# Cross-attention and expert feed-forward on one core: the loops over pairs of heads written out on all five engines

**Profile.** The page is one execution under the profiler, slowest core; times in us unless marked ns, Lnnn a source line. Parts: engine busy times, 40 slices in busy tenths (PEclk is TensorE's granted clock), DMA queues, the critical chain, the costliest instruction groups (busy, mean ns, idle before and its releaser), DMA issues.

```text
span 1277.2 us, 30811 instructions
## 1 busy us (share of the span) xinstructions
PE 1143.4 (90%) x10820; PEld 422.4 (33%) x10820; DVE 1081.8 (85%) x1254; ACT 1014.0 (79%) x1885; POOL 174.0 (14%) x230
## 2 busy tenths in 40 slices
PE   2878889999998999899999989998999998968997
PEld 1445322222222222222222222222222222433776
DVE  8777799999998999899899989998999992035997
ACT  1573678999997999799889989998999999766442
POOL 5445300000000000000000000000000000002886
PEclk9786899999998999899999999999999999979999
DMA  6322201010101010101010101011110241002100
GB/s 172 112 77 67 56 16 42 16 41 16 42 16 43 16 42 16 43 16 43 19 40 18 54 25 34 25 33 28 31 35 23 63 60 38 1 1 91 69 24 17
DMA packets 40437, 51.72 MB, mean 40 GB/s; under 512 B 15499, under 2 KB 29957, under 8 KB 40159
## 3 DMA queue, kind: packets, MB, share of 16 engines
q1 hardware_dynamic: 39335, 49.62, 14.4%
q10 hardware_dynamic: 952, 0.07, 0.1%
HBM read 38.93 MB, written 10.74 MB: 39 GB/s over the span
## 4 chain that ended last, share of the span: by engine, by line
PE 40%; DVE 34%; issue 10%; ACT 7%; SPq 3%; POOL 3%; DMA 2%; ACTq 0%; DVEq 0%; POOLq 0%
DVE space L924 28%; PE AC L1287 17%; PE PS L1274 11%; PE PS L1195 6%; ACT probs L740 4%; POOL probs L582 3%; DVE k_op L1081 2%; DMA k_parts<-space 2%; SPq L328 1%; PE PS L1412 1%; SPq L340 1%; ACT q_exp L709 1%; PE PS L1162 1%; PE PS L1438 1%; SPq L330 1%
## 5 line engine op out<-in xcount | busy, mean ns | idle before, releaser
L740 ACT ACTIVATE probs<-PS 128x512 f32<-128x512 f32 x1600 | 865.4, 595 | 102.3 <-PE PS L1274 71.7
L924 DVE TENSOR_REDUCE space<-PS 128x2 f32<-128x1024 f32 x780 | 861.0, 1174 | 58.7 <-PE PS L1195 57.8
L1287 PE MATMUL AC<-probs,v_head 128*32 128x256 f32 x6400 | 512.2, 394 | 2.4 <-ACT probs L740 0.6
L1274 PE MATMUL PS<-q_exp,k_op 64*128 64x512 bf16 x1600 | 314.3, 389 | 49.6 <-ACT q_exp L709 16.4
L1195 PE MATMUL PS<-k_op,q_max 64*128 64x512 bf16 (+1 forms) x1560 | 294.3, 375 | 12.1 <-DVE space L924 11.8
L1287 PEld LDWEIGHTS AC<-probs,v_head 128*32 128x32 f32 x6400 | 128.3, 108 | 245.6 <-issue 134.4
L1274 PEld LDWEIGHTS PS<-q_exp,k_op 64*128 64x128 bf16 x1600 | 76.8, 92 | 397.0 <-ACT probs L740 348.5
L542 POOL TENSOR_TENSOR mparts<-negmax,zero 128x8 bf16<-128x8 f32 x15 | 3.4, 229 | 725.1 <-DVE negmax L932 725.1
L1195 PEld LDWEIGHTS PS<-k_op,q_max 64*128 64x128 bf16 x1560 | 77.4, 93 | 65.9 <-DVE space L924 29.5
L582 POOL TENSOR_TENSOR probs<-k_op 128x512 f32<-128x512 f32 x64 | 79.7, 1277 | 130.7 <-ACT k_op L781 129.5
L1081 DVE TENSOR_TENSOR k_op<-PS,space 128x1024 f32<-128x1024 f32 x64 | 74.4, 1217 | 12.6 <-PE PS L1426 9.4
(11 more groups left out here) (207 smaller groups left out, 492.1 us busy)
## 6 DMA issues: line engine op xcount, KB each, us to landing
k_op<-k_parts SPq DMA_DIRECT2D x30, 312.0 KB
k_op<-k_parts SPq DMA_DIRECT2D x30, 192.0 KB
k_parts<-space SPq DMA_DIRECT2D x36, 128.0 KB, 2.4
k_op<-k_parts SPq DMA_DIRECT2D x30, 96.0 KB
v_all<-la_parts SPq DMA_DIRECT2D x24, 96.0 KB
space<-lb_parts SPq DMA_DIRECT2D x16, 128.0 KB, 7.2
q_parts<-space SPq DMA_DIRECT2D x7, 256.0 KB, 3.0
q_max<-q_parts SPq DMA_DIRECT2D x32, 56.0 KB
```

What stands on the lines that cost most here:

```text
L740: s.activation(probs[:, j % PR, hf * HALF:(hf + 1) * HALF], ST[:, ring(j, hf) % 3, :], ACT.Exp).then_inc(exp_done, 1)
L924: v.tensor_reduce(blockmax_v[par][:, c, kb, :], MU[:, u % 2 * 2:u % 2 * 2 + 2, 0:w], axis=AX.X, op=ALU.max).then_inc(mx_done, 1)
L1274: p.matmul(ST[:, ring(j, hf) % 3, :], k_op[par][rows, j * 128:(j + 1) * 128], q_exp[par][rows, :], start=True, stop=True).then_inc(st_done, 1)
L1287: ins = p.matmul(AC[32 * q:32 * q + VW, c0:c1], v_head[par][:, j, :], probs[:, j % PR, hf * HALF + c0:hf * HALF + c1], start=(k == 0 and p ...
```

**Starting point.**

- device time, median of 3 runs: 1279.53 us (1278.93 to 1280.51)
- the profiled execution: time, span: 1279.3 us, 1277.2 us
- granted PE clock, mean over the span: 0.962
- busy: PE, DVE, ACT: 1143.4 us (90%), 1081.8 us (85%), 1014.0 us (79%)
- busy: POOL: 174.0 us (14%)
- chain that ended last: PE 40%, DVE 34%, issue 10%, ACT 7%
- instructions executed: 30811

**Computes.**

```python
def _L0_xattn_ref(x, xf, q_w, q_b, k_w, k_b, v_w, v_b, ln_g, ln_b, tln_g, tln_b):
    H = 16
    dh = D // H
    xn = _layernorm(x, ln_g, ln_b)
    xfn = _layernorm(xf, tln_g, tln_b)
    q = (xn @ q_w + q_b).reshape(B, T, H, dh)
    k = (xfn @ k_w + k_b).reshape(B, N, H, dh)
    v = (xfn @ v_w + v_b).reshape(B, N, H, dh)
    att = jnp.einsum('bthd,bnhd->btnh', q, k) / np.float32(np.sqrt(dh))
    w = jax.nn.softmax(att, axis=2)
    y = jnp.einsum('btnh,bnhd->bthd', w, v).reshape(B, T, D)
    return y
...
x = x + _L0_xattn_ref(_layernorm(x, axis=-1), ctx_768, ...)
x = x + _L0_ffn_ref(_layernorm(x, axis=-1), ...)   # 8 experts, the best 2 of each token
```

**Change tried.** Each of the five hardware loops over pairs of heads becomes a Python loop, so that its body is written out 7, 6, 6, 7 and 6 times in the instruction streams of SP, POOL, ACT, DVE and PE. The jump back at the end of each pass goes away, head numbers become constants, and so do the values of the waits and the DMA addresses. No arithmetic, tile, wait or order of work is changed. `isinstance(h, int)` in the helpers, which picks the form of an address, is now true everywhere.

```diff
@@ -381,7 +381,7 @@
-            with sp.Fori(0, H // 2 - 1) as i:
+            for i in range(0, H // 2 - 1):
                 head_loads(i * 2, 0, True)
                 store_sums(i * 2, 0)
                 head_loads(i * 2 + 1, 1, True)
@@ -565,7 +565,7 @@
-            with pool.Fori(0, H // 2 - 2) as i:
+            for i in range(0, H // 2 - 2):
                 head(i * 2, 0, True)
                 head(i * 2 + 1, 1, True)
@@ -742,7 +742,7 @@
             head(0, 0, True, carried=False)
             head(1, 1, True)
-            with act.Fori(1, H // 2 - 1) as i:
+            for i in range(1, H // 2 - 1):
                 head(i * 2, 0, True)
                 head(i * 2 + 1, 1, True)
@@ -964,7 +964,7 @@
-            with dve.Fori(0, H // 2 - 1) as i:
+            for i in range(0, H // 2 - 1):
                 head(0, i * 2, True)
                 head(1, i * 2 + 1, True)
@@ -1371,7 +1371,7 @@
             head(0, 0, True, True, begun=0, carried=False)
             head(1, 1, True, True)
-            with pe.Fori(1, H // 2 - 1) as i:
+            for i in range(1, H // 2 - 1):
                 head(0, i * 2, True, True)
                 head(1, i * 2 + 1, True, True)
```

**Outcome.** Faster: a run takes 2.3% less time than it did.

The kernel with the loops written out takes 1251.24 us (median of 4 runs, 1248.72 to 1252.93), against 1280.02 us for the kernel before in its 4 runs. The ratio is 0.977, with a 95% interval of 0.9746 to 0.9794. The two profiled executions took 1279.3 and 1252.93 us, so 26.4 us are what the two traces can explain; the remaining 2.4 us of the medians' 28.8 are within the spread of the runs. That spread goes with the granted PE clock: of 12 later launches of the kernel before, the quickest took 1272.82 us at a mean clock of 0.969 and the longest 1283.88 us at 0.957.

What follows compares the result with a forecast made beforehand. The prediction took PE, DVE and ACT, all nearly full and in lock step inside the loops, to bound the kernel. From 1279.5 us it took 18.8 for jumps and 1 for register work: 1259.7 us, between 1254 and 1266.

Steps and rivals of the forecast that it cites:

- The main cause: At PE's 5 jumps back between pairs of heads: each costs 3.75 us, and writing out returns all 18.8 us.
- The mis-sized term: Waits on constants need no register work: a tenth of the gap 59.51 against 60.18 us, about 1 us over 12 heads.
- The jumps of DVE and ACT hide in PE's pause: At the boundary of a pair, DVE and ACT jump back too, hidden in PE's pause of 2.9 us.
- Against a slower kernel: Straight code running its instruction supply dry, 3.75 us in each of 12 heads, would give about 1305.7 us; chance of slower 0.03.
- the 0.9 us beyond the pause: After each jump back, the price above PE's pause: 0.9 us, taken as refilling the pipeline between PE, DVE and ACT.

**Why the prediction was right about the jumps and wrong about the size.**

**The main cause, right.** The kernel gained because five jumps back of the loops, 18.8 us, and the register work of their waits, 7.7 us, went away; the rest of the 28.8 us between the medians is spread of the runs. Each engine had a loop over pairs of heads, and at each of 5 jumps back PE stood still for 2.9 us (14.3 us in all) while DVE and ACT waited for it. The prediction took the whole price of a jump from the trace: ACT copies the maxima once a head, and this mark came 63.9 us after the one before where a jump lay between, 60.18 us where none did, so 3.75 us for a jump and 18.8 us in all. As a mean of five jumps that held: with PE alone put back into its loop the intervals were 63.46 and 59.71 us, again 3.75 us, and the kernel took 1272.3 us instead of 1251.2. With all loops kept but four of five jumps taken away, one interval of 64.95 us was left among others of 60.09 on the mean, and the kernel took 1264.7 us. Written out, the intervals from head 1 to head 13 are 59.51 or 59.52 us.

**The mis-sized term.** The prediction saw that waits on constants need no register work, and that the one interval in which PE and ACT were already written out lasted 59.51 us against 60.18 in the loop. It then counted only a tenth of that gap, 1 us over 12 heads, with no row to say why. All of the gap came back: about 0.66 us a head, 26.5 us between the first of these marks at 204 us and the last at 1064 us, less 18.8 for the jumps, 7.7 us in all. This is the step that failed; with it in full the sum would have been 1279.5 - 18.8 - 7.9 = 1252.8 us, and the profiled execution took 1252.93. The medians lie 2.4 us further apart than the profiled executions, within the spread of the runs.

**Where the register work was paid.** Not on DVE, the fullest engine of a head: with DVE alone looped, all intervals stayed at 59.51 or 59.52 us, and the interval of 59.51 us that the prediction read in the kernel before had DVE, SP and POOL in their loops too. ACT alone looped gives 59.94 us and PE alone 59.71, 0.42 and 0.2 us a head, together nearly the 0.66. In its long run of 44 reductions DVE took 48.99 us before and 48.92 after; its waits for PE around the end of a head fell from 2.64 to 2.06 us. So the register work is seen in the waits of engines for each other and not in the unbroken run. Why DVE's costs nothing at the end of a head either, where ACT's and PE's are paid, no run shows.

**"The jumps of DVE and ACT hide in PE's pause" was right for ACT, and beside the point for DVE.** ACT alone looped pauses 5 times for 1.7 us and pays 1.1 us each. PE alone looped pays 3.75 us a jump, as much as all five engines together, so ACT's 1.1 us hid behind PE's; with PE alone written out they came to light, and the kernel took 1264.8 us: 15 us of the 29 are PE's alone, and the rest needs ACT too. DVE's jump costs nothing over one pair of heads (216 instructions in the trace). Over three pairs (644) it costs a pause of 2.10 us, and 3.13 us in the interval.

**Against a slower kernel.** The prediction argued that the longer program would not run its instruction supply dry, since instructions already came from memory inside the loop. That was right: the instruction queue brought 0.95 MB in 600 us before and 0.79 after, and no interval of the straight code from head 1 on is over 59.52 us. What costs is to leave the straight order: with DVE looped over one pair its instruction queue brought 21 packets, against 26 for straight code and 32 for a loop over three pairs, and only the last pauses. The bodies whose jumps paused have 644 instructions on DVE, 514 on ACT and 2695 on PE, counted in the traces. The Trainium skill, page "Runtime: NRT & Kernel Launch", section "Instruction fetch mechanics", says that an engine streams its instructions in blocks through a small buffer of two, ahead of their use, and that a taken branch to a target outside it forces a fetch before work goes on; it gives the buffer as 512 instructions for most engines and 2048 for PE. By that rule PE's body, ACT's and DVE's long one pause and DVE's short one does not. The traces agree in each of these cases, ACT's by 2 instructions only; no run here has a body of another length between 216 and 514.

**Behind the pause.** The prediction put the rest of the price of a jump, the 0.9 us beyond the pause, down to the refilling of the pipeline. That reading did not hold, though it moved nothing in the sum; the rest goes with the clock of PE. These are the 5 us behind the second, third and fifth pause of the kernel before (window, length, busy time of PE, weight loads, DVE, ACT and POOL, the granted PE clock, DMA share, GB/s):

```profile
515.50:520.50 5.00, 4.95 (x30) 1.05 (x30) 3.58 (x3) 2.50 (x5) 0.27 (x1) 0.50 0.34 82
640.20:645.20 5.00, 4.53 (x30) 1.03 (x30) 3.91 (x4) 3.21 (x7) 0.52 (x1) 0.66 0.33 78
888.00:893.00 5.00, 4.04 (x42) 1.37 (x46) 4.35 (x4) 4.12 (x8) 0.52 (x1) 1.00 0.37 85
```

The three pauses are alike, 2.95, 2.91 and 2.72 us, and the intervals they lie in last 64.49, 63.75 and 62.63 us, so the prices are 4.3, 3.6 and 2.45 us above 60.18. Where the clock stayed at 1.00 the jump cost less than its pause, and nothing was left beyond it; the more of the stretch runs at 1.2 instead of 2.4 GHz, the more a jump costs. No run changed the clock alone, so this rests on jumps of one kernel whose pauses differ by 0.2 us. The fifth was the only one of eleven pauses of PE at a jump, in three kernels, behind which the clock stayed up. The page "TensorE: Matmul & The Clock Gate" of the Trainium skill, in its part on the clock gate, names these two levels and idleness of PE as what brings the lower one; the trace agrees in ten of these eleven pauses. Behind ACT's pause, in which PE idles for about 1 us, the clock stays at 1.00. So the 3.75 us are a mean over jumps that met different clocks, and the single jump that was left with three pairs in each pass, with a clock of 0.50 behind it, cost 4.9 us.

**What to carry to other kernels.**

Measure the price of a loop by the distance between like marks with a jump, without a jump, and in code already written out: the first difference is the jump, the second the register waits, and both count in full. Take the jump as a mean, since the PE clock behind it makes it dearer or cheaper, from 2.45 to 4.9 us here. The dearest engine at a boundary hides the others, so writing out one engine alone brings only what it stands above the next. A loop with a short body can be kept without cost, as DVE's of 216 instructions here; the bodies of 514 instructions and more on ACT, DVE and PE paused at each jump.

**What the runs showed of the hardware that was not expected.**

- A hardware loop on DVE of 216 instructions, the fullest engine in a head, jumped back 6 times and moved no interval (59.51 to 59.52 us), while the same loop over three pairs paused 2.10 us at its single jump.
- The pause differs by engine: 2.7 to 3.3 us on PE, 1.6 to 1.8 us on ACT, 2.1 us on DVE's long loop.
- Straight code is steady to the hundredth of a microsecond: 13 intervals of 59.51 or 59.52 us in a row. In the kernel before, the intervals with a jump scatter from 62.63 to 64.89 us, the shortest where the PE clock behind the pause stayed at 1.00.
